# The halo row's second attention for both values of its kept flag, and a new order of steps

### What is the reference?

```python
x = x + L0_xattn(layernorm(x), ctx)      # 16 heads of 8, softmax over 77 keys
x = x + L0_ffn(layernorm(x))             # attention over the 4 batch entries, layer norm, mixture of 8 experts with capacity, layer norm
x = x + L1_xattn(layernorm(x), ctx)      # scores = q k^T * scale; only the 32 largest of 77 kept; softmax; times values
x = x + L1_ffn(layernorm(x))             # W_r, W_k act on mu * x[t] + (1 - mu) * x[t - 1]

# in the mixture of experts:
loc = sum((cumsum(one_hot) - 1) * one_hot)   # place of the token in its expert's queue, over all 2048 tokens
keep = loc < cap                             # a token over the capacity gets 0 from its expert
```

### What was edited?

The halo's chain no longer uses the blended norm and residual. Both values of the flag (v) go through a query of their own, an attention with 2 x 16 heads on 32 partitions, a residual add, and a last norm; the flag then selects between the two normed rows (`hpick`). `hz` and `hqm` take the last row of z2v for each v and multiply it by the query weights; `pick@2`, `lturn@2`, `ask@2`, `xd@2`, `xp@2` and the halo's `x3` are gone, and so is the subtraction in `z2s@2`. The halo's root has semaphores and tiles of its own. The list ORDER is replaced as a whole; it has 58 `fill` steps instead of 56 and the same 28 `beat` steps. Core of the diff:

```diff
-CONSTS = dict(..., headrow=D, lastrow=P)
+CONSTS = dict(..., headrow=D, lastrow=2 * P)
...
-        hs = sb("hs", [H, KEYS])
+        hs = sb("hs", [2 * H, KEYS])
...
-        halo_ps = psS[:, G - 1, 0:P]
+        halo_ps = psS[:, G - 1, 0:2 * D]
...
# GpSimd
+            def nroot(_):
+                root("h", 0)
...
# ScalarE
+            def hzc(_):
+                e.wait_ge(s["halo_pe"], 1)
+                e.activation(zcol[:], halo_ps[:, 0:4].rearrange("p (v n) -> p v n", v=2)[:, :, 1], ACT.Copy).then_inc(s["halo_act"], 1)
...
# VectorE, z2s
-                e.wait_ge(s["z2_made"], 2 * t + 1)
-                e.tensor_tensor(z2v[:, t, 1], z2v[:, t, 1], z2v[:, t, 0], ALU.subtract).then_inc(s["z2_made"], 1)
+                if t < OWN:
+                    e.wait_ge(s["z2_made"], 2 * t + 1)
+                    e.tensor_tensor(z2v[:, t, 1], z2v[:, t, 1], z2v[:, t, 0], ALU.subtract).then_inc(s["z2_made"], 1)
...
-            def zfs(i):
-                t = (HALO, *range(OWN))[i]
+            def zfs(t):
...
+            def hzf(_):
+                e.wait_ge(s["h_rstd"], 2)
+                for v in range(2):
+                    e.tensor_scalar(zfh[:, v], x3h[:, v], mv["h"][:, v, 0:1], rstd["h"][:, v:v + 1], ALU.subtract, ALU.mult).then_inc(s["halo_dve"], 1)
+                e.wait_ge(s["halo_dve"], 5)
+                e.tensor_tensor(zfh[:, 1], zfh[:, 1], zfh[:, 0], ALU.subtract).then_inc(s["halo_dve"], 1)
+
+            def hpick(_):
+                hold(e, "keep_set", 1)
+                e.wait_ge(s["halo_dve"], 6)
+                e.scalar_tensor_tensor(zf[:], zfh[:, 1], keep[:, HALO:HALO + 1], zfh[:, 0], ALU.mult, ALU.add).then_inc(s["f_n"], 1)
...
             def hspread(_):
-                e.wait_ge(s["q1_T"], PART)
-                e.tensor_scalar(hq[:], C["heads"], q1T[:, HALO, P - 1:P], None, ALU.mult).then_inc(s["hq_set"], 1)
+                e.wait_ge(s["halo_pe"], 2)
+                e.tensor_tensor(hq[:], C["heads"][:, None, :].broadcast_to([P, 2, H]), halo_ps[:, 0:2, None].broadcast_to([P, 2, H]), ALU.mult)\
+                    .then_inc(s["halo_dve"], 1)
...
             def hpost(_):
-                e.wait_ge(s["halo_pe"], 4)
-                hold(e, "x2_set", 2 * PART)
-                e.tensor_tensor(x3[:, HALO], x2[:, HALO], halo_ps, ALU.add).then_inc(s["x3_made"], 1)
-                e.wait_ge(s["x3_made"], 1)
-                statistics("f", 0, [x3[:, HALO]])
+                e.wait_ge(s["halo_pe"], 6)
+                e.tensor_tensor(x3h[:], x2v[:, HALO], halo_ps.rearrange("p (v d) -> p v d", v=2), ALU.add).then_inc(s["halo_dve"], 1)
+                e.wait_ge(s["halo_dve"], 3)
+                statistics("h", 0, [x3h[:, 0], x3h[:, 1]])
...
# TensorE
+            def hz(i):
+                e.wait_ge(s["z2_made"], 2 * HALO + 1)
+                bank_free(e, "Sb", f"hz@{i}")
+                for v in range(2):
+                    ins = mm(halo_ps[:, 2 * v:2 * v + 2], z2v[:, HALO, v], ident[:, P - 2:P], start=True, stop=True)
+                ins.then_inc(s["halo_pe"], 1)
+
+            def hqm(i):
+                e.wait_ge(s["halo_act"], 1)
+                hold(e, "wg_copied", 4)
+                bank_free(e, "Sb", f"hqm@{i}")
+                mm(halo_ps[:, 0:2], Wt["wq1"], zcol[:], start=True, stop=True).then_inc(s["halo_pe"], 1)
...
# ORDER, the end of both lists
-tk@25 hx@0 pt0@1 tk@26 pc@3 exp1@3 beat@24 hpost@0 beat@25 tk@27 froot@0 fillM1@52 fillM1@53 zfs@0 ge@3 fturn@0 hcol@0 part@3 fillT1@54
-beat@26 post@0 pt1@1 pt2@1 pc@4 val0@1 pc@5 froot@1 val1@1 zfs@1 val2@1 fturn@1 beat@27 post@1 fT@0 up@0 sq@0 froot@2 fillT0@55 acts@0 zfs@2
-down@0 fturn@2 end@0 fT@1 up@1 sq@1 acts@1 down@1 end@1""".split()
+beat@22 hpost@0 fillM1@49 exp1@3 fillT0@50 fillT1@51 fillT0@52 fillT0@53 tk@23 nroot@0 beat@23 xp@0 tk@24 val0@0 xd@1 pt1@0 xp@1 pt2@0 tk@25
+pc@1 fillM1@54 weigh@2 pc@2 tk@26 beat@24 val1@0 fillT1@55 tk@27 beat@25 fillT0@56 pt0@1 hzf@0 val2@0 pc@3 ge@3 fillT0@57 hpick@0 part@3
+fturn@0 beat@26 hcol@0 post@0 pt1@1 pt2@1 pc@4 val0@1 pc@5 froot@0 val1@1 zfs@0 val2@1 fturn@1 beat@27 post@1 fT@0 up@0 acts@0 froot@1 sq@0
+zfs@1 fturn@2 down@0 fT@1 end@0 up@1 acts@1 sq@1 down@1 end@1""".split()
```

More of the change, by code:

```diff
@@ L51 @@
 VALUE = dict(wv0=D, spread=REP, ownheads=NCH * VB)
-CONSTS = dict(before=P, prio=E, prec=PART * NT, notfirst=1, blk1=HG, heads=H, headrow=D, lastrow=P)
+CONSTS = dict(before=P, prio=E, prec=PART * NT, notfirst=1, blk1=HG, heads=H, headrow=D, lastrow=2 * P)
 WEIGHTS = dict(wo0=D, inw=3 * D, outw=D, wk1=D, wq1=D, wr=D, wk=D, wv=D, wg=E)
@@ L119, in build @@
         stats, mv, veps, rstd = {}, {}, {}, {}
-        for k, n in dict(x=B, z=B, y=B, u=2, v=2, f=1).items():
+        for k, n in dict(x=B, z=B, y=B, u=2, v=2, h=2, f=1).items():
             stats[k] = sb(f"stats_{k}", [P, n, 6])
@@ L199, in build @@
         z2T = sb("z2T", [P, P])
-        q1T = sb("q1T", [P, PART, P])
+        q1T = sb("q1T", [P, OWN, P])
         S1 = w2.rearrange("p c e n -> p (c e n)")[:, 0:OWN * SW].rearrange("p (t h k) -> p t h k", t=OWN, h=H)
@@ L212, in build @@
         att1 = sb("att1", [P, D])
-        x3 = sb("x3", [P, PART, D])
-        hq = sb("hq", [P, H])
-        hs = sb("hs", [H, KEYS])
[L216 to L225, removed]
+        x3 = sb("x3", [P, OWN, D])
+        x3h = sb("x3h", [P, 2, D])
+        zfh = sb("zfh", [P, 2, D])
+        zcol = sb("zcol", [P, 2])
+        hq = sb("hq", [P, 2, H])
+        hs = sb("hs", [2 * H, KEYS])
+        hleft = sb("hleft", [2 * H, KEYS])
+        htop = sb("htop", [2 * H, ROUNDS, 8])
+        hneg = sb("hneg", [2 * H, 1])
+        hex_ = sb("hex", [2 * H, KEYS])
+        hp = sb("hp", [2 * H, KEYS])
+        hsum = sb("hsum", [2 * H, 1])
+        hrec = sb("hrec", [2 * H, 1])
+        hw = sb("hw", [2 * H, KEYS])
+        hwT = sb("hwT", [KEYS, 2 * H])
+        hat = sb("hat", [2 * H, D])
         omu = sb("omu", [P, 2])
@@ L400, in vroot, with froot @@
                 root("v", t)
-            def froot(i):
-                root("f", i)
+            def froot(t):
+                root("f", t)
+            def nroot(_):
+                root("h", 0)
             def xown(t):
@@ L652, in hwc @@
             def hwc(_):
-                e.wait_ge(s["halo_pe"], 2)
-                e.activation(hwT[:], halo_ps[0:KEYS, 0:H], ACT.Copy).then_inc(s["halo_act"], 1)
+                e.wait_ge(s["halo_pe"], 4)
+                e.activation(hwT[:], halo_ps[0:KEYS, 0:2 * H], ACT.Copy).then_inc(s["halo_act"], 1)
             def hcol(_):
@@ L674, in _ @@
                          mexp=mexp, mT=mT, oT=oT, gexp=gexp, gTc=gTc, gsc=gsc, ggc=ggc, wixc=wixc, wqxc=wqxc, lT=lT, q1c=q1c, keepS=keepS, exp1=exp1, pc=pc,
[L675 removed]
+                         hzc=hzc, hsc=hsc, hexp=hexp, hwc=hwc, hcol=hcol, fT=fT, acts=acts))
         @block.vector
@@ L990, in post @@
                 e.tensor_tensor(x3[:, t], x2[:, t], att1[:], ALU.add).then_inc(s["x3_made"], 1)
-                e.wait_ge(s["x3_made"], t + 2)
-                e.wait_ge(s["f_n"], t + 1)
-                statistics("f", t + 1, [x3[:, t]])
+                e.wait_ge(s["x3_made"], t + 1)
+                hold(e, "f_n", t + 1 if t else 0)
+                statistics("f", t, [x3[:, t]])
             def hspread(_):
-                e.wait_ge(s["q1_T"], PART)
-                e.tensor_scalar(hq[:], C["heads"], q1T[:, HALO, P - 1:P], None, ALU.mult).then_inc(s["hq_set"], 1)
+                e.wait_ge(s["halo_pe"], 2)
+                e.tensor_tensor(hq[:], C["heads"][:, None, :].broadcast_to([P, 2, H]), halo_ps[:, 0:2, None].broadcast_to([P, 2, H]), ALU.mult)\
+                    .then_inc(s["halo_dve"], 1)
             def htk(_):
-                e.wait_ge(s["halo_act"], 1)
+                e.wait_ge(s["halo_act"], 2)
                 for r in range(ROUNDS):
@@ L1013, in hweigh @@
             def hweigh(_):
-                e.wait_ge(s["halo_act"], 2)
+                e.wait_ge(s["halo_act"], 3)
                 hold(e, "htop_step", 2 * ROUNDS - 1)
@@ L1049, in _ @@
                          nm=nm, xadd=xadd, zstats=zstats, qs=qs, red=red, soft=soft, softw=softw, wv=wv, res=res, ystats=ystats, gate=gate,
-                         gown=gown, seen0=seen0, seen1=seen1, cap=cap, ux=ux, x2s=x2s, z2s=z2s, pick=pick, zfs=zfs, tk=tk, ge=kept_keys, part=part, post=post, hspread=hspread,
+                         gown=gown, seen0=seen0, seen1=seen1, cap=cap, ux=ux, x2s=x2s, z2s=z2s, pick=pick, zfs=zfs, hzf=hzf, hpick=hpick, tk=tk, ge=kept_keys, part=part, post=post, hspread=hspread,
                          htk=htk, hweigh=hweigh, hsel=hsel, hpost=hpost, sq=sq, end=end))
@@ L1328, in val @@
                 return f
+            def hz(i):
[9 more added lines that the diff above has]
+                mm(halo_ps[:, 0:2], Wt["wq1"], zcol[:], start=True, stop=True).then_inc(s["halo_pe"], 1)
             def hS(i):
-                e.wait_ge(s["hq_set"], 1)
+                e.wait_ge(s["halo_dve"], 1)
```

(59 more changed lines are left out.)

44 lines of the change are left out of this document (10 added, 34 removed).

### Where does the old version spend its time?

One profiled execution on the slowest core, in us unless ns is written; L12 is line 12 of the kernel. 1 busy time (PEld: TensorE's weight loads), 2 busy tenths in 40 slices (PEclk: granted clock), 3 DMA queues, 4 the chain that ended last, 5 costly groups with the idle time before them and its releaser, 6 DMA issues.

```text
span 228.2 us, 4242 instructions; the slowest of 8 cores (224.7 to 228.2 us)
## 1 busy us (share of the span) xinstructions
PE 195.0 (85%) x1355; PEld 144.0 (63%) x1355; DVE 181.0 (79%) x728; ACT 110.1 (48%) x334; POOL 97.6 (43%) x138
## 2 busy tenths in 40 slices
PE   7279889999999999999999989598866757798693
PEld 4154668888687868898899867386521212363272
DVE  0547994967779988899698797875899999999952
ACT  2223897878868767868447346244022021410231
POOL 1214060006482287754982535965582087140120
PEclk9999999999999999999999999979999999999997
DMA  1999940000000000000000000000000000000000
GB/s 43 166 287 344 350 160 2 3 0 3 0 0 3 1 1 3 1 3 0 0 3 0 3 3 0 0 0 0 3 1 0 1 0 3 1 0 0 0 4 23
DMA packets 2662, 8.09 MB, mean 35 GB/s; under 512 B 635, under 2 KB 1488, under 8 KB 2384
## 3 DMA queue, kind: packets, MB, share of 16 engines
q1 hardware_dynamic: 2208, 7.19, 10.4%
q10 hardware_dynamic: 432, 0.63, 1.0%
HBM read 7.69 MB, written 0.13 MB: 34 GB/s over the span
## 4 chain that ended last, share of the span: by engine, by line
PE 48%; DVE 36%; DMA 5%; POOL 5%; issue 3%; ACT 1%; ACTq 0%; POOLq 0%; DVEq 0%
PE psM L1188 13%; DVE w1T L955 9%; DVE top L953 8%; PE psT L1176 6%; DMA for_values<-in_value 5%; PE psS L1164 4%; PE psT L1231 4%; PE psM L1217 4%; PE psM L1125 3%; PE psT L1063 3%; DVE top L771 2%; POOL prod L366 2%; PE psM L1238 2%; PE psM L1202 1%; DVE s L776 1%
## 5 line engine op out<-in xcount | busy, mean ns | idle before, releaser
L1188 PE MATMUL psM<-vblk,pT 128*128 128x81 f32 (+1 forms) x320 | 37.8, 272 | 0.0
L1188 PEld LDWEIGHTS psM<-vblk,pT 128*128 128x128 f32 (+1 forms) x320 | 37.0, 192 | 0.4 <-ACT pT L551 0.4
L528 ACT ACTIVATE e<-psS,top 128x77 f32<-128x77 f32 x128 | 29.2, 347 | 4.5 <-DVE top L771 4.4
L1380 PE MATMUL psT<-warm_in 128*128 128x512 bf16 x84 | 22.4, 381 | 9.5 <-DVE top L953 4.5
L771 DVE TENSOR_REDUCE top<-psS 128x8 f32<-128x616 f32 x32 | 24.4, 792 | 4.6 <-PE psS L1164 4.3
L366 POOL TENSOR_TENSOR prod<-qkv 128x512 f32<-128x512 f32 x16 | 19.9, 1274 | 12.1 <-DVE qkv L812 10.1
L1176 PE MATMUL psT<-early,e 128*128 128x128 f32 (+1 forms) x160 | 23.5, 276 | 0.1
L1176 PEld LDWEIGHTS psT<-early,e 128*128 128x128 f32 (+1 forms) x160 | 17.8, 141 | 6.8 <-issue 4.2
L1380 PEld LDWEIGHTS psT<-warm_in 128*128 128x128 bf16 x84 | 6.6, 100 | 22.0 <-DVE top L953 9.4
L1164 PE MATMUL psS<-kblk,q0T 32*128 32x308 f32 x128 | 13.2, 481 | 2.0 <-DVE kblk L706 1.1
L819 DVE TENSOR_REDUCE sc<-prod 128x16 f32<-128x512 f32 x16 | 10.8, 680 | 4.9 <-POOL prod L366 4.9
(11 more groups left out here) (270 smaller groups left out, 424.6 us busy)
## 6 DMA issues: line engine op xcount, KB each, us to landing
w1T<-in_w1T SPq DMA_DIRECT2D x1, 2064.0 KB
w<-in_w SPq DMA_DIRECT2D x1, 2048.0 KB
xs<-in_x SPq DMA_DIRECT2D x3, 256.0 KB, 12.0
weights<-in_weights SPq DMA_DIRECT2D x1, 644.0 KB, 10.9
rows<-in_rows SPq DMA_DIRECT2D x1, 576.0 KB, 12.6
for_values<-in_value ACTq DMA_DIRECT2D x1, 314.5 KB, 11.1
xs<-in_x ACTq DMA_DIRECT2D x1, 256.0 KB, 6.3
consts<-in_consts SPq DMA_DIRECT2D x1, 230.5 KB, 10.9
```

Source lines behind the costliest of these rows:

```text
L528: ins = e.activation(e0[:, u % 2, h * KEYS:(h + 1) * KEYS], scores_ps[:, h // HG, h % HG], ACT.Exp, bias=top0[:, u % 2, h:h + 1])
L1188: ins = mm(pv_thrice[:, :, at:at + VB], pT[0:CHUNK[c], u % 2, c], v[:, None, :].broadcast_to([CHUNK[c], 3, VB]), start=(c == 0), stop=(c = ...
L1380: mm(T0, warm_in[:], warm_in[:, None, :].broadcast_to([P, 4, P]), start=True, stop=True, skip_group_check=True)
```

### How long did it take before?

| | before |
|---|---|
| median of 3 runs | 230.65 us (228.95 to 232.87) |
| the profiled execution | 230.03 us, span of its slowest core 228.2 us |
| spans of the 8 cores | 224.7 to 228.2 us |
| TensorE matmul busy | 195.0 us (85%), 1355 instructions |
| VectorE busy | 181.0 us (79%), 728 |
| ScalarE busy | 110.1 us (48%), 334 |
| GpSimd busy | 97.6 us (43%), 138 |
| chain of waits, by engine | TensorE 48%, VectorE 36%, DMA 5%, GpSimd 5%, issue 3%, ScalarE 1% |

### Faster or slower?

Change in run time: +1.3%.

The changed kernel takes 232.88 us (median of 20 runs) against 229.70 us before (20 runs); the ratio is 1.0133, with a 95% interval of 1.0109 to 1.0157. It is slower, by some 3 us. Executions in which the cores of one die ran slower as a whole (five of the 20 after, up to 249.4 us) are left out of the ratios and of the tables by core. The profiled execution took 232.48 us; the span of its slowest core, core 2, is 230.6 us, and the eight spans are 224.0 to 230.6 us.

A forecast was written before the change was run, and what follows sets the result against it. TensorE bounds up to 110 us, a serial chain to 167.5, VectorE to 214.8. About 1 us from the order and a nearly cancelling halo (1.75 against 1.54 us) gave no change beyond 2%: 229.5 us, range 226.0 to 233.0.

The forecast's parts named there:

- a win of about 1 us from the order: Between 110 and 167.5 us, waits of a serial chain through several engines: the new order wins about 1 us.
- a halo that nearly cancels: In the VectorE-bound stretch from 167.5 to 214.8 us: halo work of about 1.75 us added against 1.54 us removed.
- its strongest way to slower: GpSimd's delayed blends stall VectorE before the last top-k steps, order loses waits at 110-167.5 us: 235.5 us; slower, chance 0.09.
- the early stretch: From 18 to 110 us TensorE is busy 89.62 of 92.00 us, so a new order can win little.
- The 1.20 us subtraction: Halo subtraction on VectorE after 167.5 us, removed by the change; its length looked like a collision with GpSimd's work.
- a part came back: The prediction allowed that the subtraction's collision with GpSimd can reappear beside another instruction; no size given.
- The added work: VectorE after 167.5 us: statistics 0.29, aggregation 0.2, wider add 0.27, scalings, subtraction and selection 1.0 us more; about 1.75 us.
- the halo by itself gives no more than 1 us either way: The halo part alone, its extra scalings between last top-k step and last weighting, moves the time at most 1 us.

The follow-up runs named there:

- one mixed kernel with such a seam: The kernel before, with only its steps up to the second mask of the value spread in the new sequence: 234.47 us, ratio 1.0207.

### Why was the prediction wrong?

The main cause of the loss is the new sequence of the steps ahead of the top-k. With those steps put back in the old sequence, and the halo, the top-k stretch and the tail left as changed, the kernel took 229.66 us, 1.0008 times the time of before (0.9967 to 1.0049), against 1.0133 for the whole change. The forecast was 229.5 us and no change; 232.88 us lies just inside its range of 226 to 233 us, but that is luck: the terms of its sum were a win of about 1 us from the order and a halo that nearly cancels, and a loss ahead of the top-k stood only in its strongest way to slower. What failed is the step that the new order wins, and with it the step that the early stretch, having little to win, can be left out of the sum.

- *That TensorE, busy 89.62 of 92 us up to 110 us, leaves a new order little to win.* True as far as it goes, but a loss there was put at nothing, and a busy TensorE is no reason against one. The new order puts 16 matmuls of the value spread between the first queries and the first scores. With only the steps up to the sixth scores (some 45 us) in the new order, the kernel before took 1.0076 times its time (1.0047 to 1.0104). Its median core stayed at 225.9 us. What it lost, it lost on cores with a low clock: 22 of 96 had a mean granted clock of 0.957 or less and took 228.7 us, the others 225.3 us, and in 11 of 12 executions the slowest core was one of the 22. On the one that was profiled the clock was at 1.2 instead of 2.4 GHz from about 8 to 25 us, and it took 3 us longer to the top-k than the other seven. In the old order the low clock of the start was over by 21 us on all 32 cores of four profiles, and there it cost less than 1 us on average (151.5 against 150.7 us, and 148.7 against 147.8 us, from the stored first queries to the top-k, means of two profiles). The metric is the slowest of eight cores, and with the new order about one core in five was a slow one of this kind.
- *That the new order wins about 1 us between 110 and 167.5 us.* This step failed in its sign. It took the idle 7 us of TensorE there as room to gain, with no look at the new order of the steps. At the full clock TensorE works 101.04 instead of 102.05 us between 40 and 147 us (core 0), waiting for VectorE and ScalarE in more places; that is 1.0 of the 2.4 us by which this core takes longer from its stored first queries to the top-k, and the rest was not traced. With the new order from the sixth scores on and the old one up to there, the changed kernel took 1.0075 times the time of before (1.0044 to 1.0107), not on cores with a low clock alone: 227.4 against 225.9 us for the median core, and 151.1 against 148.5 us from the stored first queries to the top-k.
- *That the halo's added and removed VectorE time nearly cancel, 1.75 against 1.54 us.* At its places in the new order this held: the top-k stretch got 1.2 us shorter, the tail behind the last top-k step 0.6 us longer, and with the old order ahead of them the kernel took the time of before. The 1.20 us subtraction did vanish with its collision, but a part came back, as the prediction had allowed: the halo's wide multiply took 0.98 instead of 0.67 us, beside a GpSimd instruction of 1.22 us. The added work was put too high: the wide add took 0.40 us, the two statistics 0.50 us, the scalings, the subtraction and the selection 0.6, 0.29 and 0.34 us; with 0.2 us for the aggregation that is 2.3 us, against 0.27 + 0.29 + 0.18 + 0.34 us for the add, the statistics, the aggregation and the scaling that they replace: some 1.3 us more.
- *That the halo by itself gives no more than 1 us either way.* Not at the places of the old order: with the halo changed and every step in the old sequence, the kernel took 1.0133 times the time of before (1.0061 to 1.0204). There TensorE stood idle for 2 us while VectorE made the halo's scalings, and on three of eight cores its clock then fell: 20 value matmuls took 4.30 instead of 2.31 us on one of them. That this makes the whole 1.33% is not shown, as the slowest core of that profile was not one of the three. The new order has transposes and value matmuls of other steps around those scalings: TensorE is busy 2.17 of the 3 us behind the last top-k step, where the halo in the old sequence left it 1.3 us, and none of the eight profiled cores shows a low clock in the nine microseconds behind that step.
- *The strongest way to slower: GpSimd's residual blends stall VectorE before the last top-k steps, and the new order loses waits between 110 and 167.5 us, 235.5 us.* Half of it happened. The blends took 0.40 to 0.46 us each, and the top-k stretch did not lengthen; the loss ahead of the top-k did come.

The low clock itself is told by its rows: in the changed kernel TensorE had worked from 1.2 to about 6 us and then stood idle until the first weights came at 8.4 to 9.8 us, and on seven of the eight cores the granted clock fell to 0.50 in that time or soon behind it (7.9 to 11.0 us). The Trainium skill, "TensorE: Matmul & The Clock Gate", section "Part 1: The HAM clock gate", says that the array's clock is halved by default and that activity releases it. The trace agrees in that these low stretches begin in idle time or soon behind it. Not shown is why the new order of the first steps keeps the clock low for longer, to about 25 us. One core suggests that what costs is a low clock behind some 20 us, and not the place of the spread, but no run of its own shows it: in the kernel before with 16 more idle matmuls at its start, one core with the spread in its old place had a low clock from about 20.7 to 24.1 us and took 152.2 us from the stored first queries to the top-k, the other seven 147.6 to 149.1 us. With 12 more idle matmuls at the start of the changed kernel five of eight profiled cores showed no low clock at the start any more, but the slowest was low from about 11 to 25 us again, and the time stayed at 232.89 us.

### What carries over to other kernels?

A sequence found anew for a whole kernel is many changes; judge it by stage against the old one, from a point that leaves out when inputs arrive (here from the first stored queries), and put back whole stages at points where both sequences have done the same work, since a seam elsewhere has a cost of its own (one mixed kernel with such a seam lost 2.1%, more than the change did). Where the metric is the slowest of several cores, look at the slow cores' clock before the typical core's chain: work that is put ahead of the first step that all wait for is paid double on the core whose clock is low (here the 16 matmuls of the spread, 3.59 us on such a core and 1.94 us at the full clock). Idle matmuls belong where TensorE would wait for a chain on another engine, and new work on that other engine makes the wait longer.

### What did the runs show that was not expected?

- At the start of these kernels the granted clock differs from core to core in one execution: in the profile of the changed kernel, core 4 had the full clock from about 4 us on and kept it past 170 us, core 0 was back at it by about 13 us and core 2 only by about 25 us, with the same instructions.
- A core's mean granted clock leaves out a low clock that lasts from the very start. Core 1 of the kernel before has a mean of 0.985, and its row for 15 to 20 us reads 1.00; but its idle matmuls took 0.63 us there, against 0.38 us on core 0, and two of its query matmuls 2.07 us against 1.13 us. The times of like matmuls tell it.
- Bridging the wait for the first weights with idle matmuls made the typical core of both kernels 1.3 to 1.4 us faster (225.9 to 224.6 us and 227.4 to 226.0 us) and the slowest core 0.5 us faster at most (227.8 to 227.3 us, and 230.9 to 231.0 us).
